# Graph attention over 8192 rows: the low half of the value table placed at a 32-byte boundary, its sum column written apart, two more slots for scaled groups

### What is the reference?

```python
h = jnp.maximum(_layernorm(x, axis=-1), 0.0)          # x: 8192 x 256, float32
h = h @ W1 + b1
e = jax.nn.leaky_relu((h @ a1)[:, None] + (h @ a2)[None, :] + b2, 0.2)
attention = jnp.where(adj > 0, e, -1e12)              # adj: 8192 x 8192, int32
attention = jax.nn.softmax(attention, axis=1)
out = x + jax.nn.elu(attention @ h)
```

### What was edited?

The two halves of a chunk lay one behind the other, each with its sum column in front: the high features in columns 1 to 256, the low sum in 257 and the low features in 258 to 513. Now the high features are columns 0 to 255, the high sum is 256, the low sum is 257 and the low features start at column 272. A chunk's pitch stays 528 columns. VectorE writes a low half with two operations in place of one and waits for both before it counts the group. Two slots are added in the buffer that later holds the thresholds (tau), so that the table of slots, the waits for them and the time at which tau is loaded change, and the part of the PLUS table's groups that VectorE makes ahead of tile 0's masks is one longer. The declaration of the semaphore s_half_low is left out below.

```diff
--- before
+++ after
@@ -69,8 +69,8 @@
     CH = QN // R
     FD = F + 1
     FE = F + 2
-    PITCH = 2 * FD + 14
-    HALF = (slice(0, FD), slice(FD, 2 * FD))
+    PITCH = 2 * F + 16
+    LOW_AT = F + 16
     KK = F // P
     PACK = 4
     PB = QN // (R * PACK)
@@ -128,7 +128,9 @@
         gamma_tbl = nc.dram_tensor("gamma_tbl", [N, 1], F32).ap()
         tau_tbl = nc.dram_tensor("tau_tbl", [QUADS, QN], F32).ap()
 
-        tau = sb("tau", [P, QN], F32)
+        tau_room = sb("tau_room", [P, 2 * TB * FD], F32)
+        tau = tau_room[:, 0:QN]
+        beside = tau_room[:, :].rearrange("p (o k f) -> p o k f", o=2, k=TB)
         work = sb("work", [P, 6 * 1024], F32)
         is_lo = work[:, 0:CH * P // 2].bitcast(F16).rearrange("p (k i e) -> p k i e", i=P, e=PAIR)
         is_hi = tau[:, :].bitcast(F16)[:, 0:CH * TILES].rearrange("p (k t e) -> p k t e", t=TILES, e=PAIR)
@@ -275,6 +277,7 @@
         s_sca = sem("s_sca")
         s_hi = sem("s_hi")
         s_low = sem("s_low")
+        s_half_low = sem("s_half_low")
         s_adj = [sem(f"s_adj{g}") for g in range(QUADS)]
         s_first = sem("s_first")
         s_last = sem("s_last")
@@ -320,12 +323,16 @@
 
             return 1 if what == ONE_MINUS and b == 1 else 0
 
+        SLOTS = (0, 1, 4, 5, 6, 7, 2, 3, 0, 1, 7, 6, 2, 3, 0, 1)
+
         def slot_of_group(j):
 
-            o = j % (2 + SPARE) if j < 12 else j % 2
-            return scaled[:, o, :, :] if o < 2 else spare[:, o - 2, :, :]
-
-        SLOT_LAST = {j: j - 2 - SPARE for j in range(2 + SPARE, 12)} | {12: 6, 13: 7, 14: 12, 15: 13}
+            o = SLOTS[j]
+            return scaled[:, o, :, :] if o < 2 else beside[:, o - 2, :, :] if o < 4 else spare[:, o - 4, :, :]
+
+        def last_in_slot(o, j):
+
+            return max((i for i in range(j) if SLOTS[i] == o), default=None)
 
         def mixed(T, lists):
 
@@ -362,7 +369,7 @@
             sp.dma_start(tau_tbl.rearrange("g (m r) -> m g r", m=CH),
                          tau_t.rearrange("m (g r) -> m g r", g=QUADS)).then_inc(s_table, 16)
             sp.wait_ge(s_table, 48)
-            sp.wait_ge(s_adj[QUADS - 1], 16)
+            sp.wait_ge(s_low, STEPS + CREDIT["s_low"])
             for q in range(QUADS):
                 sp.dma_start(tau[R * q:R * q + R, :], tau_tbl[q:q + 1, :].broadcast_to((R, QN))).then_inc(s_tau, 16)
 
@@ -560,13 +567,13 @@
 
             def scale(dst, c, m0, nth):
                 for k in range(TB):
-                    nc.scalar.activation(dst[:, k, 1:FD], h32[:, m0 + k, 0:F], ACT.Copy,
+                    nc.scalar.activation(dst[:, k, 0:F], h32[:, m0 + k, 0:F], ACT.Copy,
                                          scale=fac_low[:, c, bass.ds(m0 + k, 1)])
-                nc.scalar.activation(dst[:, :, 0], fac_low[:, c, bass.ds(m0, TB)], ACT.Copy).then_inc(s_sca, 1)
+                nc.scalar.activation(dst[:, :, F], fac_low[:, c, bass.ds(m0, TB)], ACT.Copy).then_inc(s_sca, 1)
                 act.wait_ge(s_sca, nth)
 
             def high(src, c, m0):
-                nc.scalar.activation(tables[:, c, bass.ds(m0, TB), HALF[HIGH]], src,
+                nc.scalar.activation(tables[:, c, bass.ds(m0, TB), 0:FD], src,
                                      ACT.Copy, scale=1.0 / LOW_SCALE).then_inc(s_hi, 1)
 
             def y_step(v, o):
@@ -575,11 +582,14 @@
                 high(scaled[:, o, :, :], MINUS, v * HG + o * TB)
 
             def x_group(j):
-                if j in SLOT_LAST:
-                    act.wait_ge(s_low, SLOT_LAST[j] + 1 + CREDIT["s_low"])
+                before_it = last_in_slot(SLOTS[j], j)
+                if before_it is not None:
+                    act.wait_ge(s_low, before_it + 1 + CREDIT["s_low"])
+                elif SLOTS[j] in (2, 3):
+                    act.wait_ge(s_hot, SORT)
                 scale(slot_of_group(j), PLUS, j * TB, j + 1)
-                if j >= 12:
-                    act.wait_ge(s_low, j - 3 + CREDIT["s_low"])
+                if j >= STEPS - SPARE:
+                    act.wait_ge(s_low, last_in_slot(j - (STEPS - SPARE) + 4, j) + 1 + CREDIT["s_low"])
                 high(slot_of_group(j), PLUS, j * TB)
 
             act.wait_ge(s_fac, 1)
@@ -609,8 +619,8 @@
                     first.then_inc(s_copy, 1)
                 act.wait_ge(s_num, T + 1)
                 act.wait_ge(s_half, T + CREDIT["s_half"])
-                nc.scalar.activation(ex, parts[:, b, 0, 1:FD], ACT.Exp, scale=rden[:, :])
-                nc.scalar.activation(pos, parts[:, b, 0, 1:FD], ACT.Relu, scale=rden[:, :]).then_inc(s_elu, 1)
+                nc.scalar.activation(ex, parts[:, b, 0, 0:F], ACT.Exp, scale=rden[:, :])
+                nc.scalar.activation(pos, parts[:, b, 0, 0:F], ACT.Relu, scale=rden[:, :]).then_inc(s_elu, 1)
 
             def pair(G):
                 for b in range(2):
@@ -809,9 +819,14 @@
             def low_of(src, c, m0, made):
 
                 dve.wait_ge(s_hi, made)
-                nc.vector.scalar_tensor_tensor(out=tables[:, c, bass.ds(m0, TB), HALF[LOW]],
-                                               in0=tables[:, c, bass.ds(m0, TB), HALF[HIGH]], scalar=-LOW_SCALE,
-                                               in1=src, op0=ALU.mult, op1=ALU.add).then_inc(s_low, 1)
+                nc.vector.scalar_tensor_tensor(out=tables[:, c, bass.ds(m0, TB), LOW_AT:LOW_AT + F],
+                                               in0=tables[:, c, bass.ds(m0, TB), 0:F], scalar=-LOW_SCALE,
+                                               in1=src[:, :, 0:F], op0=ALU.mult, op1=ALU.add).then_inc(s_half_low, 1)
+                nc.vector.scalar_tensor_tensor(out=tables[:, c, bass.ds(m0, TB), FD:FE],
+                                               in0=tables[:, c, bass.ds(m0, TB), F:FD], scalar=-LOW_SCALE,
+                                               in1=src[:, :, F:FD], op0=ALU.mult, op1=ALU.add).then_inc(s_half_low, 1)
+                dve.wait_ge(s_half_low, made * 2)
+                dve.sem_inc(s_low, 1)
 
             def plus_low(j):
                 low_of(slot_of_group(j), PLUS, j * TB, j + 1)
@@ -861,7 +876,7 @@
             nc.vector.tensor_scalar(z, z, 0.0, None, ALU.max).then_inc(s_grid, 1)
             dve.wait_ge(s_mean, 1)
             put(nc.vector.tensor_scalar(hmean[:, :], bank[MEAN][:, 0:F], 1.0 / N, None, ALU.mult))
-            for j in range(3, 6):
+            for j in range(3, 7):
                 plus_low(j)
             lists = list_ends(dve)
             plus_end = plus_pairs(dve, 1)
@@ -921,32 +936,32 @@
 
                 dve.wait_ge(s_copy, S + 1)
                 if what == MIXED:
-                    nc.vector.scalar_tensor_tensor(out=parts[:, b, 0, 1:FD], in0=acc[b][0][LOW][:, 0:F], scalar=1.0 / LOW_SCALE,
-                                                   in1=parts[:, b, 0, 1:FD], op0=ALU.mult, op1=ALU.add).then_inc(s_mix, 1)
-                    nc.vector.scalar_tensor_tensor(out=parts[:, b, 1, 1:FD], in0=acc[b][1][LOW][:, 0:F],
-                                                   scalar=gamma_low[:, bass.ds(S, 1)], in1=parts[:, b, 1, 1:FD],
+                    nc.vector.scalar_tensor_tensor(out=parts[:, b, 0, 0:F], in0=acc[b][0][LOW][:, 0:F], scalar=1.0 / LOW_SCALE,
+                                                   in1=parts[:, b, 0, 0:F], op0=ALU.mult, op1=ALU.add).then_inc(s_mix, 1)
+                    nc.vector.scalar_tensor_tensor(out=parts[:, b, 1, 0:F], in0=acc[b][1][LOW][:, 0:F],
+                                                   scalar=gamma_low[:, bass.ds(S, 1)], in1=parts[:, b, 1, 0:F],
                                                    op0=ALU.mult, op1=ALU.add).then_inc(s_mix, 1)
                     dve.wait_ge(s_mix, S * 2 + 2)
                     nc.vector.tensor_tensor(parts[:, b, 0, :], parts[:, b, 0, :], parts[:, b, 1, :], ALU.add).then_inc(s_sum, 1)
                 else:
                     dve.sem_inc(s_mix, 2)
-                    nc.vector.scalar_tensor_tensor(out=parts[:, b, 0, 1:FD], in0=acc[b][bank_of(b, what)][LOW][:, 0:F],
+                    nc.vector.scalar_tensor_tensor(out=parts[:, b, 0, 0:F], in0=acc[b][bank_of(b, what)][LOW][:, 0:F],
                                                    scalar=1.0 / LOW_SCALE,
-                                                   in1=parts[:, b, 0, 1:FD], op0=ALU.mult, op1=ALU.add).then_inc(s_sum, 1)
+                                                   in1=parts[:, b, 0, 0:F], op0=ALU.mult, op1=ALU.add).then_inc(s_sum, 1)
 
             def numerator(S, b):
 
                 dve.wait_ge(s_sum, S + (1 + CREDIT["s_sum"]))
                 nc.vector.scalar_tensor_tensor(out=total[:, :], in0=parts[:, b, 0, FD:FE], scalar=1.0 / LOW_SCALE,
-                                               in1=parts[:, b, 0, 0:1], op0=ALU.mult, op1=ALU.add).then_inc(s_tail, 1)
+                                               in1=parts[:, b, 0, F:FD], op0=ALU.mult, op1=ALU.add).then_inc(s_tail, 1)
                 dve.wait_ge(s_tail, S * 4 + 1)
```

(12 more changed lines are left out.)

### Where does the old version spend its time?

One profiled execution on the slowest core, in us unless ns is written; L12 is line 12 of the kernel. 1 busy time (PEld: TensorE's weight loads), 2 busy tenths in 40 slices (PEclk: granted clock), 3 DMA queues, 4 the chain that ended last, 5 costly groups with the idle time before them and its releaser, 6 DMA issues.

```text
span 1105.3 us, 25903 instructions
## 1 busy us (share of the span) xinstructions
PE 1046.4 (95%) x9067; PEld 913.3 (83%) x9067; DVE 812.2 (73%) x1411; ACT 229.0 (21%) x536; POOL 720.4 (65%) x687
## 2 busy tenths in 40 slices
PE   7994399999999999999999999999999999799996
PEld 6883278888888888888888888888888888688885
DVE  6968878877777777776666666677776666789772
ACT  5777732222222000000000000000000000000101
POOL 4760546766665777767667666777666678884651
PEclk9995599999999999999999999999999999899998
DMA  8600888888886888888888888888888885324870
GB/s 197 132 0 0 320 288 332 326 318 339 305 317 240 331 334 328 325 339 300 314 311 316 315 319 320 322 319 320 317 309 312 318 301 219 141 72 179 312 278 19
DMA packets 54266, 295.83 MB, mean 268 GB/s; under 512 B 8160, under 2 KB 17248, under 8 KB 21344
## 3 DMA queue, kind: packets, MB, share of 16 engines
q0 software_dynamic: 43488, 285.25, 69.2%
q1 hardware_dynamic: 10752, 10.29, 4.3%
HBM read 286.92 MB, written 8.59 MB: 267 GB/s over the span
## 4 chain that ended last, share of the span: by engine, by line
PE 90%; DVE 5%; issue 2%; DMA 1%; SPq 1%; ACT 0%; POOL 0%; ACTq 0%; DVEq 0%; POOLq 0%
PE acc L1179 85%; PE acc L1118 4%; PE acc L1110 1%; SPq L342 1%; DVE tables L812 1%; DVE work L888 1%; DMA adj_ring<-in_adj,adj_idx 1%; DMA tables<-in_x 1%; DVE work L915 1%; DVE work L802 0%; ACT scaled L563 0%; DVE late L668 0%; DVE tau L803 0%; DVE tables L690 0%; DVE adj_ring L804 0%
## 5 line engine op out<-in xcount | busy, mean ns | idle before, releaser
L1179 PE MATMUL acc<-tables,work 128*128 128x258 f16 (+1 forms) x8576 | 955.7, 273 | 22.2 <-DVE work L915 16.3
L1179 PEld LDWEIGHTS acc<-tables,work 128*128 128x128 fp8e4 x8576 | 838.1, 98 | 139.9 <-issue 23.3
L434 POOL DMA_INDIRECT adj_ring<-in_adj,adj_idx_now x248 | 338.7, 1366 | 166.2 <-issue 83.9
L888 DVE TENSOR_SCALAR work<-adj_ring 128x2048 fp8e4<-128x2048 int32 x244 | 336.6, 1398 | 64.7 <-DMA adj_ring<-in_adj,adj_idx_now 36.5
L915 DVE STREAM_TRANSPOSE work<-work 128x512 uint32<-128x512 uint32 x268 | 186.0, 698 | 94.1 <-PE acc L1179 93.7
L472 POOL DMA_INDIRECT out<-late,out_idx_now x64 | 160.1, 2502 | 124.1 <-DVE late L960 120.2
L612 ACT ACTIVATE late<-late,rden 128x256 f32<-128x256 f32 x64 | 32.5, 509 | 520.6 <-DVE late L948 520.6
L604 ACT ACTIVATE late<-acc 128x258 f32<-128x258 f32 x64 | 24.7, 386 | 306.4 <-PE acc L1179 306.3
L466 POOL DMA_INDIRECT late<-in_x,x_idx_now x64 | 64.8, 1012 | 19.4 <-issue 18.9
L956 DVE SCALAR_TENSOR_TENSOR late<-late 128x256 f32<-128x256 f32 x64 | 27.3, 427 | 65.7 <-ACT late L613 65.7
L1118 PE MATMUL acc<-adj_ring 128*128 128x258 f32 x256 | 66.7, 384 | 2.2 <-DVE adj_ring L705 1.2
(11 more groups left out here) (161 smaller groups left out, 445.6 us busy)
## 6 DMA issues: line engine op xcount, KB each, us to landing
tables<-in_x SPq DMA_DIRECT2D x24, 256.0 KB, 10.5
adj_ring<-in_adj,adj_idx_now POOLq DMA_INDIRECT x248, 7.9
tables<-in_x SPq DMA_DIRECT2D x12, 128.0 KB, 4.0
tau<-tau_tbl SPq DMA_DIRECT2D x4, 256.0 KB, 7.9
late<-in_x,x_idx_now POOLq DMA_INDIRECT x64, 8.6
out<-late,out_idx_now POOLq DMA_INDIRECT x64
tables<-in_x SPq DMA_DIRECT2D x8, 64.0 KB, 2.3
adj_ring<-in_w SPq DMA_DIRECT2D x1, 256.0 KB, 2.7
```

The lines of the kernel that those rows point to most:

```text
L434: nc.gpsimd.indirect_dma_start(adj_ring[:, g, :], None, adj_rows, bass.IndirectOffsetOnAxis(ap=rows, axis=0))\
L888: nc.vector.tensor_scalar(dst, src, 0, None, ALU.is_gt, saturate=False).then_inc(s_last, 1)
L1179: last = nc.tensor.matmul(acc[b][where][a][:, 0:(FE, F)[a]], turned[:, slot_, m % PB, :, m // PB], tables[:, c, m, cols], start=(m == 0), ...
```

### What were the times without the change?

| | |
|---|---|
| median of 3 runs | 1106.66 us (1105.49 to 1108.35) |
| time of the profiled execution | 1107.0 us |
| its span | 1105.3 us |
| mean granted TensorE clock | 0.969 |
| TensorE matmul busy | 1046.4 us, 95% |
| VectorE busy | 812.2 us, 73% |
| GpSimd busy | 720.4 us, 65% |
| ScalarE busy | 229.0 us, 21% |
| chain of work that ended last | TensorE 90%, of which L1179 85%; VectorE 5% |

### Did it help?

Run time went down by 0.63%.

| | before | changed |
|---|---|---|
| median | 1106.8 us (1104.1 to 1108.6, 10 runs) | 1098.3 us (1097.6 to 1103.7, 10 runs) |
| span of the profiled execution | 1105.3 us | 1096.1 us |
| L1179 (now L1194), busy | 955.7 us | 944.6 us |
| first matmul of tile 0 | 131.06 us | 136.28 us |

The ratio is 0.9937, with a 95% interval of 0.992 to 0.9955: faster by 0.6%. The forecast was 1100.5 us.

The account below looks back on a forecast made before the run. The prediction took TensorE to bound the kernel: 1106.7 - 4 (alignment) - 1.6 (start) - 1 (clock) = 1100.1, rounded up to 1100.5 us for the later tau load; range 1093.5 to 1106 us in 8 cases of 10.

Parts of the forecast that it names:

- 4 us from alignment: Steady stretch: moving the low operand onto a 32-byte boundary lets TensorE's matmuls issue sooner, gaining 4 us.
- 1.6 us from an earlier start: Start: last low part about 3 us earlier, less 0.6 us for short VectorE operations, net gain 1.6 us.
- 1 us of clock: After TensorE's idle before tile 1: of 1.7 us lost to the lower granted clock, perhaps 1 us comes back.
- TensorE sets the steady stretch: Steady stretch: TensorE is always busy, 110.25 ns a matmul, of which 3.1 ns are not streaming.
- a third of 12: Low matmuls: 4288 x 2.8 ns = 12 us if all the excess delayed the next matmul; a third, 4 us, taken.
- two more slots shorten ScalarE's wait: Start: two slots and low(6) made during VectorE's adjacency wait end the last low part about 3 us earlier.
- the second operation delays tile 0 by 0.6 us: Start: three short VectorE operations, at most 0.20 us each, before the first tile start TensorE 0.6 us later.
- TensorE's idle time behind tile 0 goes: Before tile 1 at 150.31 us: the 2.23 us idle vanishes, and perhaps 1 us of lost clock returns.
- later additions cost nothing: After the start: the added short operations fall where VectorE is 70% busy and cost nothing.

### Why was the prediction right in its result and wrong in three of its terms?

The time forecast, 1100.5 us with a range of 1093.5 to 1106, held the measured 1098.3 us. The change is faster because TensorE reads the low half from 544 bytes into a chunk in place of 516. It issues a matmul every 109.59 ns in place of 110.56, over 8576 matmuls 8.3 us. With the low half alone put back to column 258 the rate went back to the old one and the time to 1106.9 us. The rest of the change adds up to nothing: two more slots, with what goes with them, are worth 6.4 us (1106.3 to 1099.9 us with them alone), and the second VectorE operation of each group with the wait behind it costs 7.0 us (1099.9 to 1106.9 us). Each of these two differences is sure to 2 or 3 us only.

That the forecast came within 2.2 us is in part luck, as two errors had opposite signs. It had 4 us from alignment, 1.6 us from an earlier start and 1 us of clock. Of the 9.2 us by which the profiled executions differ, 8.3 us are the rate; up to matmul 7296 of 8576, behind which TensorE stands idle for 5 to 6 us in every kernel, the start and a new gap took 2.2 us back, and 3.1 us came from the gap behind that matmul (0.6 us) and the stretch after it (2.6 us beyond the rate), for which the forecast had no term.

- **That TensorE sets the steady stretch, and that its interval holds more than streaming.** Right. It is busy for all of 500 us before and after, at a granted clock of 1.00, which is 2.4 GHz. 257 columns are 107.1 ns.
- **That alignment gives back about 4 us, a third of 12.** The mechanism was right and this term was mis-sized. The forecast read 2.8 ns from the mean durations of the two forms (274 ns for the low form against 272, with two columns fewer) and took a third of it, a choice without a row behind it. The pair of matmuls became 221.1 - 219.2 = 1.9 ns shorter, two thirds of that excess. The term was worth 8.3 us. The forecast took a 32-byte boundary for what matters; with the low half at 528 bytes, a multiple of 16 only, the rate is the same.
- **That two more slots shorten ScalarE's wait and the last low part ends about 3 us earlier.** This step failed in the changed kernel: the wait grew from 3.09 to 6.63 us, and the last low part ended at 144.65 us, 2.2 us later than before. It would have held with one operation a group: with the slots alone on the kernel before, the longest wait was 2.17 us and the last low part ended at 137.33 + 1.23 = 138.56 us, 3.9 us earlier.
- **That the second operation delays tile 0 by 0.6 us.** This step failed most: tile 0 began 5.2 us later (136.28 against 131.06). A short operation was priced at 0.20 us, and only three were counted, where ten groups come before tile 0's first matmul. What was missed is the wait for both operations. A group takes 1.46 us from one to the next in place of 1.14 us, of which the four-column operation holds 0.10 us and the wait and count 0.22 us. The four groups just ahead of the masks give 1.1 us by this; the wait also keeps VectorE's queue from running ahead.

The last point is seen in the chain of waits of the changed kernel, just behind the fourth low part; columns are start, us, and what (DVEq is VectorE's instruction queue):

```profile
119.83 0.56 DVEq L316
...
120.77 0.32 DVEq L316
...
121.39 0.30 DVEq L310
...
122.62 1.32 DVE work L903
```

The register loads of the list ends and of the pair count (L316, L310) begin only when the low part is done, and with the steps behind them they take until 122.62 us. With the slots alone the same loads of the list ends run from 112.5 us on, before and beside the four low parts (112.97 to 117.60 us). First that kernel, then the changed one; the last two times of a row are the starts of the first and the last load:

```profile
L315 DVEq TENSOR_LOAD <-ends_i x2: 315/436/557, 112.5 to 113.5; - x2
```

```profile
L316 DVEq TENSOR_LOAD <-ends_i x2: 315/436/556, 119.8 to 120.8; - x2
```

The first mask stands at 122.62 us against 117.89 us with the slots alone, 4.7 us later: 1.0 us because the low parts ahead of these four ran longer, 1.1 us in the four themselves, and 2.7 us in the loads. Not all of this arrives at TensorE. With the slots alone the second mask waits 1.53 us for adjacency rows and starts at 122.66 us; in the changed kernel it starts at 126.33 us, 3.7 us later. The three low parts between the four masks then add 1.4 us, and tile 0 begins 5.0 us later (136.28 against 131.24 us). The operation and the wait behind it were not run apart, so what each would cost without the other is not shown.

- **That TensorE's idle time behind tile 0 goes, and with it the lost clock.** Right in that the 2.23 us are gone and the granted clock from 150 to 160 us is 1.00 in place of 0.83. But the forecast had the gap go because tile 1 would be ready earlier; here it went because tile 0 came later, and TensorE was behind all the same: of the 7.1 us that the rate gives up to matmul 7296 only 4.9 us arrived.
- **That later additions cost nothing.** Nearly right: one gap of 0.45 us at 364 us, where the loop over the first eight pairs ends. All the kernels with two operations have this gap, of 0.38 to 2.81 us, whichever the slots, and neither kernel with one operation has it. What sets its size was not tried.
- **No term for the end of the kernel.** The last 1280 matmuls gained 2.6 us beyond the rate, which the forecast did not have. With the slots alone, at the old rate, they gained 2.2 us, so by these traces it comes with the slots or the later tau load; how was not tried.

The parts side by side, in median times. The kernel before, measured anew beside each, had medians of 1106.3 to 1106.8 us:

| | one VectorE operation, low at 258 | two operations, low at 258 | two operations, low at 272 |
|---|---|---|---|
| old slots | 1106.6 us | not run | 1107.0 us |
| two more slots | 1099.9 us | 1106.9 us | 1098.3 us |

By this the second operation costs 7.0 us with the new slots. With the old ones it would be 1107.0 - (1106.6 - 8.3) = 8.7 us. One operation with an aligned low half would therefore be near 1099.9 - 8.3 = 1091.6 us; this is an estimate, and no such kernel was run.

The Trainium skill, in "TensorE: Matmul & The Clock Gate", section "Back-to-back issue gap", gives N / 2.4 + 2.5 ns as the gap of an isolated matmul at the full clock, and says that in a stream of weight loads and matmuls the formula is too low at small N and too high at large N. For 257 columns the formula is an estimate of 109.6 ns. The kernels with the low half at 528 or 544 bytes, which are such a stream, agree with the formula (109.59 ns measured); the kernel before lay 0.97 ns above it.

### What carries over to other kernels?

Before a stream of matmuls is called bound by its columns, compare the interval with that of another operand layout: here a start at 516 in place of 528 or 544 bytes cost 1.9 ns for each 256-column float16 operand, 8.3 us in all. Price a split operation by what its completion wait does to the engine's queue, and not by its own 0.10 us. And when a change has parts, run each of them alone: two parts of about 7 us with opposite signs looked like none.

### What did the runs show of the hardware?

- A 256-column float16 moving operand that starts 516 bytes into a chunk of 1056 bytes costs 1.9 ns more than one that starts at 528 or 544 bytes (4525 against 4565 matmuls in 500 us), and the latter two are equal. Other starts were not tried, so whether 16 bytes are the boundary is open, and so is whether it matters that the operand at 516 bytes begins where the other one ends.
- A 258-column operand does not become slower when it is moved from 0 to 4 bytes (4565 in both). With 254 columns from 516 bytes the pair is still 1.6 ns slower than with 256 from 544 bytes.
- A wait of VectorE's queue for VectorE's own result exposed register loads that were hidden: they started at 119.8 us, behind the low part, in place of 112.5 us, and from the low part to the next mask it took 2.94 us in place of 0.28 us.
